# Expert products of a routed feed-forward layer: fp32 against three fp32r products of split operands

## The edit

The experts' weights are split once into a high half (fp32r) and a low half by VectorE, at the start of a slot near the end of the first part. In the second part ScalarE writes each gelu twice, as fp32 and as fp32r, VectorE subtracts to get the low half, and TensorE makes three fp32r products in place of each fp32 one. The buffers that only the first part uses are placed so that the new halves share their memory.

```diff
@@ second part, TensorE
-            pe.wait_ge(wd_loaded, 16)
+            pe.wait_ge(wd_parts, 2)
...
                 if n > 0:
-                    pe.wait_ge(C_["hid"], n)
+                    pe.wait_ge(C_["h_hi"], n)
                 hidden(h, ps[:, C_HID + h, :], cx_hi[:, q.two], cx_lo[:, q.two]).then_inc(C_["hid_ps"], 1)
...
-                after(pe, C_["hid"], q, 0, NCH)
+                after(pe, C_["h_lo"], q, 0, NCH)
                 after(pe, C_["out"], q, 2)
+                acc, tokens = bank(B_Y + q.two)[:, b, :], slice(b * P, (b + 1) * P)
                 for h in range(NCH):
-                    m = nc.tensor.matmul(bank(B_Y + q.two)[:, b, :], chT[:, q.two, h, b * P:(b + 1) * P],
-                                         wd[:, bass.ds(w * (NCH * C) + h * C, C)], start=(h == 0),
-                                         stop=(h == NCH - 1))
+                    at = bass.ds(w * (NCH * C) + h * C, C)
+                    nc.tensor.matmul(acc, chT_hi[:, q.two, h, tokens], wd_hi[:, at], start=(h == 0), stop=False)
+                    nc.tensor.matmul(acc, chT_hi[:, q.two, h, tokens], wd_lo[:, at], start=False, stop=False)
+                for h in range(NCH):
+                    at = bass.ds(w * (NCH * C) + h * C, C)
+                    m = nc.tensor.matmul(acc, chT_lo[:, q.two, h, tokens], wd_hi[:, at], start=False, stop=(h == NCH - 1))
                 m.then_inc(C_["y_ps"], 1)
@@ second part, ScalarE
                     nc.scalar.activation(chT[:, q.two, h, :], ps[:, C_HID + h, :], ACT.Gelu,
                                          bias=b1f[:, h:h + 1]).then_inc(C_["hid"], 1)
+                    nc.scalar.activation(chT_hi[:, q.two, h, :], ps[:, C_HID + h, :], ACT.Gelu,
+                                         bias=b1f[:, h:h + 1]).then_inc(C_["h_hi"], 1)
@@ first part, VectorE
+            def split_wd():
+
+                dve.wait_ge(wd_loaded, 16)
+                V.tensor_copy(wd_hi[:], wd[:]).then_inc(wd_parts, 1)
+                dve.wait_ge(wd_parts, 1)
+                V.tensor_tensor(wd_lo[:], wd[:], wd_hi[:].bitcast(F32), ALU.subtract).then_inc(wd_parts, 1)
...
+                if t == NG + 2:
+                    split_wd()
                 d_norm2(t)
@@ second part, VectorE
+            def c_hlo(t):
+                q = back(t, 2, NQ)
+                if q is None:
+                    return
+                for h in range(NCH):
+                    dve.wait_ge(C_["hid"], q.n * NCH + h + 1)
+                    dve.wait_ge(C_["h_hi"], q.n * NCH + h + 1)
+                    V.tensor_tensor(chT_lo[:, q.two, h, :], chT[:, q.two, h, :], chT_hi[:, q.two, h, :].bitcast(F32),
+                                    ALU.subtract).then_inc(C_["h_lo"], 1)
...
                 c_lo(t)
+                c_hlo(t)
                 c_out(t)
```

More of the change, by code:

```diff
@@ L89, in build @@
         wd = sb("wd", [P, NE * NCH * C])
+        wd_hi = sb("wd_hi", [P, NE * NCH * C], F32R)
+        wd_lo = sb("wd_lo", [P, NE * NCH * C], F32R)
         bd_all = sb("bd_all", [P, NE * C])
@@ L123, in build @@
         rstd = sb("rstd", [P, 2, TPG])
[L124 to L129, removed]
         nmax = sb("nmax", [P, 2, TPG])
-        pr = sb("pr", [P, 2, TPG, P])
         psumr = sb("psumr", [P, 2, TPG])
         rsum = sb("rsum", [P, 2, TPG])
-        pT = sb("pT", [P, 2, N])
-        ex = sb("ex", [P, 2, TPG, C])
-        rr = sb("rr", [P, 2, TPG, C])
         rowb = sb("rowb", [P, RING, TPG, ROW])
@@ L173, in build, with sb1 @@
         next_row = sb("next_row", [P, NE], I32)
+        with ExitStack() as early:
+            def sb1(name, shape):
+                return early.enter_context(nc.sbuf_tensor(name, shape, F32))
+            gT = sb1("gT", [P, 2, N])
+            f2 = sb1("f2", [P, RING, TPG, C])
+            lg = sb1("lg", [P, 2, TPG, P])
+            relu = sb1("relu", [P, 2, TPG, P])
+            pr = sb1("pr", [P, 2, TPG, P])
+            pT = sb1("pT", [P, 2, N])
+            ex = sb1("ex", [P, 2, TPG, C])
+            rr = sb1("rr", [P, 2, TPG, C])
+            fn = sb1("fn", [P, 2, TPG, C])
+            fT = sb1("fT", [P, RING, N])
+        hT_hi, hT_lo = sb("hT_hi", [P, 2, NCH, N], F32R), sb("hT_lo", [P, 2, NCH, N], F32R)
         crow = rowb
-        cxn, chT = xn2, hT
+        cxn, chT, chT_hi, chT_lo = xn2, hT, hT_hi, hT_lo
         cx_hi, cx_lo = xT_hi, xT_lo
@@ L196, in build @@
         w1_parts = sem("w1_parts")
+        wd_parts = sem("wd_parts")
         ident_ok = sem("ident_ok")
@@ L216, in build @@
         out_sent = [sem(f"out_sent{i}") for i in range(2)]
-        C_ = {n: sem("c_" + n) for n in ["xn", "xT_ps", "x_hi", "x_lo", "hid_ps", "hid", "y_ps", "base", "out", "turn", "ids"]}
+        C_ = {n: sem("c_" + n) for n in ["xn", "xT_ps", "x_hi", "x_lo", "hid_ps", "hid", "h_hi", "h_lo", "y_ps", "base", "out", "turn", "ids"]}
         def hold(eng, *waits):
```

## The program it belongs to

```python
def _L0_ffn_ref(x, W1, b1, Wg, bg, Wd, bd):       # C = 128, HID = 512, E = 8
    xf = x.reshape(-1, orig_shape[-1])            # 16,384 tokens
    H = jax.nn.gelu(xf @ W1 + b1, approximate=False)
    probs = jax.nn.softmax((H @ Wg + bg) / TEMP, axis=-1)
    assign = jnp.argmax(probs, axis=-1)
    out = jnp.zeros_like(xf)
    for e in range(Wd.shape[0]):
        y = H @ Wd[e] + bd[e]
        sel = (assign == e)[:, None]
        out = out + jnp.where(sel, probs[:, e:e + 1] * y, 0.0)
    return out.reshape(orig_shape)
```

## The kernel as it stood

| what | value |
|---|---|
| time, median of 3 runs | 669.71 us (668.48 to 670.59) |
| profiled execution: its time, its span | 669.13 us, 667.4 us |
| busy over the span: PE, PEld, DVE, ACT, POOL | 90%, 75%, 75%, 66%, 58% |
| 60 to 340 us (first part): PE, DVE, ACT busy | 274.51, 270.98, 256.40 us of 280 |
| 430 to 530 us (second part): PE, PEld, DVE, ACT busy | 100.00, 91.44, 58.20, 45.83 us of 100 |
| granted TensorE clock, 430 to 530 us | 1.00 of full speed |

### Its profile

The page is one execution under the profiler, slowest core; times in us unless marked ns, Lnnn a source line. Parts: engine busy times, 40 slices in busy tenths (PEclk is TensorE's granted clock), DMA queues, the critical chain, the costliest instruction groups (busy, mean ns, idle before and its releaser), DMA issues.

```text
span 667.4 us, 16712 instructions
## 1 busy us (share of the span) xinstructions
PE 600.3 (90%) x4338; PEld 498.4 (75%) x4368; DVE 503.4 (75%) x2041; ACT 439.8 (66%) x876; POOL 387.7 (58%) x585
## 2 busy tenths in 40 slices
PE   3779999999999999999999750699999999999993
PEld 2568777777777777777777530599999899999993
DVE  4689999999999999999998735456565656656551
ACT  0469898989898989899999750444444444444350
POOL 4223766667676767576755445046656565656566
PEclk9999999999999999999999975799999999999998
DMA  5441313121212131222210002222323232232220
GB/s 131 101 153 35 90 54 93 54 90 56 89 57 89 58 88 57 85 61 83 65 53 31 24 26 79 53 62 77 82 74 84 74 85 77 78 81 75 79 60 27
DMA packets 66348, 47.88 MB, mean 72 GB/s; under 512 B 9143, under 2 KB 60855, under 8 KB 66258
## 3 DMA queue, kind: packets, MB, share of 16 engines
q1 hardware_dynamic: 56626, 29.15, 16.3%
q0 software_dynamic: 8480, 17.13, 7.9%
q10 hardware_dynamic: 1152, 0.54, 0.3%
HBM read 29.13 MB, written 18.17 MB: 71 GB/s over the span
## 4 chain that ended last, share of the span: by engine, by line
PE 46%; ACT 17%; DVE 17%; issue 13%; POOL 4%; DMA 1%; SPq 1%; POOLq 0%; ACTq 0%; DVEq 0%
PE ps L658 17%; ACT hT L752 8%; PE ps L536 7%; PE ps L538 6%; PE ps L537 6%; DVE fn L873 4%; ACT L761 4%; DVE pr L924 3%; ACT L752 3%; PE ps L502 3%; DVE rowb L944 3%; DVE rr L935 2%; PE ps L627 2%; POOL rows L394 2%; POOL out L421 1%
## 5 line engine op out<-in xcount | busy, mean ns | idle before, releaser
L394 POOL DMA_INDIRECT rows<-rowb,desti x128 | 129.0, 1008 | 112.1 <-DVE desti L1054 80.8
L421 POOL DMA_INDIRECT out<-xb,desti x136 | 132.8, 977 | 49.5 <-issue 49.2
L803 ACT ACTIVATE hT<-ps,b1f 128x512 f32<-128x512 f32 x136 | 88.7, 691 | 85.2 <-PE ps L538 85.2
L658 PE MATMUL ps<-wd,hT 128*128 x1088 | 126.9, 275 | 0.0
L658 PEld LDWEIGHTS ps<-wd,hT 128*128 128x128 f32 x1088 | 124.2, 192 | 0.1
L536 PE MATMUL ps<-xT_hi,w_hi 128*128 128x512 f32 x264 | 114.7, 434 | 6.8 <-ACT xT_hi L743 2.9
L537 PE MATMUL ps<-xT_hi,w_lo 128*128 128x512 f32 x264 | 105.4, 399 | 0.0
L538 PE MATMUL ps<-xT_lo,w_hi 128*128 128x512 f32 x264 | 105.3, 399 | 0.0
L1176 DVE SCALAR_TENSOR_TENSOR xb<-ps,rowb,xb 128x128 f32<-128x128 f32 x136 | 38.3, 345 | 73.4 <-PE ps L658 73.4
L752 ACT ACTIVATE hT<-ps,b1f 128x512 f32<-128x512 f32 x128 | 81.5, 695 | 0.9 <-PE ps L538 0.5
L536 PEld LDWEIGHTS ps<-xT_hi,w_hi 128*128 128x128 f32 x264 | 50.6, 192 | 22.6 <-issue 5.7
(11 more groups left out here) (158 smaller groups left out, 1298.2 us busy)
## 6 DMA issues: line engine op xcount, KB each, us to landing
rowb<-rows SPq DMA_DIRECT2D x132, 66.0 KB, 1.9
xb<-x SPq DMA_DIRECT2D x32, 256.0 KB, 2.9
adjb<-adj SPq DMA_DIRECT2D x32, 256.0 KB
out<-xb,desti POOLq DMA_INDIRECT x136, 2.3
rows<-rowb,desti POOLq DMA_INDIRECT x128
bd_all<-L_ffn_bd SPq DMA_DIRECT2D x1, 512.0 KB, 5.7
rows<-padrow ACTq DMA_DIRECT2D x4, 66.0 KB, 1.7
rows<-padrow SPq DMA_DIRECT2D x4, 66.0 KB, 2.1
```

The costliest lines, as they stand in the source:

```text
L394: nc.gpsimd.indirect_dma_start(rows[:, :], bass.IndirectOffsetOnAxis(desti[:, g.ring, b:b + 1], 0), rowb[:, g.ring, b, :], None, bounds_ch ...
L421: nc.gpsimd.indirect_dma_start(out_rows[:, :], bass.IndirectOffsetOnAxis(ctok[:, q.ring, b:b + 1], 0), cout[:, q.ring, b, :], None, bounds ...
L658: m = nc.tensor.matmul(bank(B_Y + q.two)[:, b, :], chT[:, q.two, h, b * P:(b + 1) * P], wd[:, bass.ds(w * (NCH * C) + h * C, C)], start=(h ...
L803: nc.scalar.activation(chT[:, q.two, h, :], ps[:, C_HID + h, :], ACT.Gelu, bias=b1f[:, h:h + 1]).then_inc(C_["hid"], 1)
```

## Forecast, written ahead of the run

TensorE was taken to bound the second part throughout. The 669.7 us of before plus 58 us for the experts' products plus 7 us for the weight split gave 735 us, between 692 and 768; slower 0.85.

## Measured

The edit cost 9.8% of the run time.

The kernel went from 670.15 us to 736.00 us (735.29 to 736.86, four runs): 1.098 times the time of before (95% interval 1.096 to 1.101). The profiled execution took 735.29 us, with a span of 733.5 us. Over the span TensorE's matmuls are busy 90% as before, VectorE went from 75% to 81% and ScalarE from 66% to 70%.

What follows compares the result with a forecast made beforehand.

Steps and rivals of the forecast that it cites:

- each product costs 0.11 us: Experts' products, second part: each of 48 fp32r products costs 0.11 us, 5.28 us a group, 1.71 us more than now.
- The term: Experts' 48 fp32r products on TensorE, second part: 1.71 us more a group, +58 us over 34 groups.
- the doubled gelus and the low halves: ScalarE's eight gelus (about 5.5 us a group) and VectorE's four subtractions stay below the 8.5 us period and add nothing.
- the split of the weights: VectorE's queue, last slots of the first part: two operations of 4,096 columns, about +7 us.
- the bound from the rows: Weight split on VectorE: at most 11 us, eight times 0.69 us for each of two operations, less the copy's faster rate.
- the product term: Experts' 48 fp32r products at 0.11 us each on TensorE, second part: +58 us over 34 groups.
- the split term: Splitting the experts' weights on VectorE near the end of the first part: about +7 us.
- the other side: Experts' fp32r loads hide or run faster: 0.06 us a product, 23 us less, kernel at 654 us; faster given 0.12.
- the longer loop through ScalarE and VectorE: Second part: proviso to the 654 us case, that this loop might take back the gain; no size given.

## Looking back

### Why the prediction held, and where it was off

The main cause of the slowdown: every fp32r product of the experts has 128 moving columns and its own load of 128 weight columns, and the load sets the step of 0.111 us; 128 columns alone would stream in about 0.06 us, an estimate from the 0.23 us of the fp32r products of 512 columns. The change puts 48 such products in place of 32 fp32 records that cost 0.112 us each, so that TensorE, which binds the second part throughout, works 5.31 us on a group's experts in place of 3.57 us. With half of the moving columns the step stayed at 0.11 us; with half of the weight columns it fell to 0.06 us; with the products alone put back to fp32 the kernel took 680.07 us; with 16 of the 48 loads saved by products of 256 columns the kernel took 681.74 us in place of 736.00 us.

The Trainium skill states in TensorE: Matmul & The Clock Gate, section LDWEIGHTS (loading the stationary operand), that a load takes its columns divided by 1.2 in ns, whatever the rows. That gives, as estimates, 107 ns for 128 columns and 53 ns for 64. The distances between products agree, with 0.111 us and 0.06 us; at 0.06 us the 128 columns that stream beside the load may set the step as well. The records of single loads are longer, 192 ns and 135 ns, and overlap. The Trainium skill's section Back-to-back issue gap, on the same page, gives about 81 ns for each product of 128 columns in a sustained stream of loads and products. This trace shows 0.111 us for fp32r, and the measurement decides.

Point by point:

- That each product costs 0.11 us, as a transpose and an fp32 pass do, because the load no longer hides under 128 columns. Held: 0.111 us. The term was 58 us; the periods grew by 56.0 us and what follows the last group's cast by 3.8 us, 59.8 us together. With the products alone put back to fp32 the kernel took 680.07 us, 55.9 us less.
- That the doubled gelus and the low halves add nothing under a period of 8.5 us. Held: TensorE is busy without a gap from 440 to 690 us at a period of 8.60 us, and ScalarE idles 103.1 us waiting for it. With the fp32 products back and a period of 6.82 us, the same additions were no longer free of cost: the 33 steps took 4.4 us more than in the kernel before.
- That the split of the weights delays the end of the first part by about 7 us. Held, with some luck: the bound from the rows was 11 us, and no row told how much less it would be. The cast took 2.28 us, the subtraction 4.42 us, and the second part started 6.3 us later.
- The sum was 735 us; 736.00 us was measured. That it came within 1 us is luck in part, as the product term was about 2 us low and the split term 0.7 us high.
- That on the other side, if the loads hid or ran faster, the experts would take 2.9 us and the kernel would end at 654 us, unless the longer loop through ScalarE and VectorE took that back. This step failed in its price: with loads of 64 columns, and most products at 0.06 us, the kernel still took 709.14 us. It was not that loop but TensorE's own queue, which computes the products' register addresses and loads the expert numbers, that then bound at 7.85 us a group. With the addresses fixed as well it was 676.81 us, at 6.87 us a group, the loads of the expert numbers still in the way and VectorE 93% busy. Neither of these runs was faster than the kernel before.

### What to carry to other kernels

Several cheap products in place of a dear one don't pay where each brings its own weight load: price a small product by the larger of load and stream, and count loads, not columns. Splitting fp32 into three fp32r products loses with 128 moving columns, where each costs 0.11 us, as much as one of the two fp32 records (5.31 us a group in place of 3.57 us). With 512 columns it should gain, as an estimate: an fp32 product of 512 columns in the first part of the kernel before (L466, with what follows it; start us, us) takes 205.91 - 205.06 = 0.85 us, and three fp32r products at 0.23 us take 0.70 us; no run here tries that.

```profile
205.06 1.02 PE L466 MATMUL ps<-fT,pair 128*128 128x512 f32 x2
205.91 0.60 PE L580 MATMUL ps<-ident,gS 128*128 128x128 f32 x4
```

A quarter of one of its two records, about 0.11 us, is an estimate of what 128 columns stream in an fp32 record, as long as the load: by it the fp32 records lost next to nothing to their loads, and the fp32r products, which stream in half of that, lose half of their time. Where products are small, give one loaded operand more columns first, for example the high and low halves side by side (681.74 us in place of 736.00 us). Before counting on a cheaper product, look for what comes right behind it: here the queue's address arithmetic and expert numbers at 7.85 us a group, and without the address arithmetic 6.87 us, both above the 6.82 us of the kernel before.

### What the runs showed of the hardware

With the experts' moving operand cut to 64 columns, and loads of 128 columns as before, TensorE's records stayed busy without a gap, and yet the granted clock fell to 0.50 (1.2 GHz) in the hidden products behind them, from 1.00 (2.4 GHz) during the small ones. The kernel with fewer columns was 64 us slower, 799.93 us in place of 736.00 us. TensorE's queue can be the bound by itself: with 48 products at register addresses a group took 7.85 us although most of their steps were 0.06 us, TensorE idled 1.17 us while its queue loaded four expert numbers at about 0.29 us each, and fixing the addresses took 32 us off the kernel (709.14 to 676.81 us). VectorE's cast from fp32 to fp32r in SBUF ran at nearly twice the rate of the subtraction of the same size (2.28 us against 4.42 us for 4,096 columns).
